# Attention in one slot order: queries projected two slots ahead and transposed one ahead, next head's keys transposed in slot 15

## What was changed

In the general slot, the queries of s + 1 are transposed right behind the early probability transposes of s - 1, and the projection of s + 2 stands behind the second piece of scores. The special order of slot 0 of a head is gone: the next head's keys are transposed in slot 15, behind the last scores, into banks 5 and 6. The work on the next head's keys and values begins one slot earlier (slots 10 to 13 and 14), two more slots run ahead of the first, `nqrs` has four buffers, and the output product waits for the rotation of a query two slots ahead. ACT, DVE and POOL follow in the same order.

```diff
-        KV_PAIRS = dict(zip(range(11, 15), range(4)))
-        K_SCALE = 15
+        KV_PAIRS = dict(zip(range(10, 14), range(4)))
+        K_SCALE = 14
...
             if slot >= 1:
                 turns += [("p", slot - 1, kt) for kt in early(slot - 1)]
+            turns.append(("q", slot + 1))
             for j in range(SET):
-                if j == (2 if tile_of(slot) >= NT // 2 else SET - 1):
-                    turns.append(("q", slot + 1))
+                if j == 2 and slot % STEPS == STEPS - 1:
+                    turns += [("k", slot, m) for m in range(2)]
...
-            return 5 if key[0] == "q" else 6
+            return 5 + key[2] if key[0] == "k" else 5
```

The order on DVE (ACT has the same order, with `exp` for `scale_scores`):

```diff
+                if scored:
                     scale_scores(s, 0)
+                if values:
+                    prob_low(s - 1, early(s - 1))
+                    row_totals(s - 1)
+                if exists(s + 1, last):
+                    query_low(s + 1)
+                if scored:
                     scale_scores(s, 1)
...
                 if scored:
                     scale_scores(s, 2)
+                if exists(s + 2, last):
+                    rope(s + 2)
...
-                if exists(s + 1, last) and big:
-                    query_low(s + 1)
+                if s == STEPS - 1 and not last:
+                    keys_low(g + 1)
```

The order on PE:

```diff
-                    if scored:
-                        scores(s, 0)
-                    if values:
-                        for kt in early(s - 1):
-                            transpose_probs(s - 1, kt)
-                    if exists(s + 1, last):
-                        project(s + 1)
-                    if scored:
-                        scores(s, 1)
-                    if values:
-                        weigh_values(s - 1, 0)
+                if values:
+                    for kt in early(s - 1):
+                        transpose_probs(s - 1, kt)
+                if exists(s + 1, last):
+                    transpose_queries(s + 1)
+                if scored:
+                    scores(s, 1)
+                if exists(s + 2, last):
+                    project(s + 2)
+                if values:
+                    weigh_values(s - 1, 0)
                 if scored:
                     scores(s, 2)
                 if values:
                     weigh_values(s - 1, 1)
                 if scored:
                     scores(s, 3)
-                if exists(s + 1, last) and big:
-                    transpose_queries(s + 1)
+                if s == STEPS - 1 and not last:
+                    transpose_keys(g + 1)
                 if exists(s - 3, last):
                     output(s - 3)
...
-                if exists(s + 1, last) and not big:
-                    transpose_queries(s + 1)
                 if values:
                     weigh_values(s - 1, 3)
...
                 def output(s):
-                    if exists(s + 4, last):
-                        pe.wait_ge(q_rope, g * STEPS + s + 5)
+                    if exists(s + 5, last):
+                        pe.wait_ge(q_rope, g * STEPS + s + 6)
```

More of the change, by code:

```diff
@@ L589, in attention_stage @@
         qsum = sb("qsum", [P, SET * HD])
-        qss, qvar, nqrs = sb("qss", [P, 2, SET]), sb("qvar", [P, 2, SET]), sb("nqrs", [P, 2, SET])
+        qss, qvar, nqrs = sb("qss", [P, 2, SET]), sb("qvar", [P, 2, SET]), sb("nqrs", [P, 4, SET])
         qpow = sb("qpow", [P, SET])
@@ L678, in turn_before @@
             for before in reversed(turns[:turns.index(key)]):
+                if last and before[0] == "k":
+                    continue
                 if bank_of(before) == bank_of(key) and exists(before[1], last):
@@ L806, in queries @@
                     wait(q_pow, g * STEPS + s + 1)
-                    pool.tensor_scalar(nqrs[:, s % 2, :], qpow[:], -1.0, None, ALU.mult).then_inc(q_rs, 1)
+                    pool.tensor_scalar(nqrs[:, s % 4, :], qpow[:], -1.0, None, ALU.mult).then_inc(q_rs, 1)
                 def divide(s):
@@ L826, in slot @@
                 if s < 0:
-                    return queries(0)
+                    return queries(s + 2)
                 if s == K_SCALE and not last:
@@ L831, in slot @@
                     divide(s - 2)
-                if exists(s + 1, last):
-                    queries(s + 1)
-                if exists(s - 2, last):
                     output_high(s - 2)
                     output_low(s - 2)
+                if exists(s + 2, last):
+                    queries(s + 2)
                 if last:
@@ L865, in _ @@
             key_rms(0)
+            slot(0, -2)
             slot(0, -1)
@@ L904, in squares, with keys_high @@
                                        accum_out=qss[:, s % 2, h:h + 1]).then_inc(q_sq, 1)
+                def keys_high(head):
+                    if s > 0:
+                        act.wait_ge(score_mm, g * STEPS * SET + STEPS * SET)
+                    for m in range(2):
+                        act.wait_ge(kT_mm, 2 * head + m + 1)
+                        act.activation(kT_h[:, m * HALF:(m + 1) * HALF], ps[:, 5 + m, :], ACT.Copy).then_inc(kT_hi, 1)
                 def query_high(s):
@@ L928, in prob_high @@
                         act.activation(pT_h[:, u % FBUF, :], turn_bank(("p", s, kt)), ACT.Copy).then_inc(pT_hi, 1)
+                if s < 0:
+                    if s == -2:
+                        squares(0)
+                        keys_high(0)
+                    else:
+                        query_high(0)
+                        squares(1)
+                    return
                 scored, values = exists(s, last), exists(s - 1, last)
-                big = tile_of(s) >= NT // 2
                 if values:
                     prob_high(s - 1, early(s - 1))
[L934 to L938, removed]
-                    if values:
-                        prob_high(s - 1, arrivals(s - 1, 0))
+                if scored:
                     exp(s, 0)
+                if exists(s + 1, last):
+                    query_high(s + 1)
+                if scored:
                     exp(s, 1)
-                else:
-                    if scored:
-                        exp(s, 0)
-                    if exists(s + 1, last):
-                        squares(s + 1)
-                    if scored:
-                        exp(s, 1)
-                    if values:
-                        prob_high(s - 1, arrivals(s - 1, 0))
+                if values:
+                    prob_high(s - 1, arrivals(s - 1, 0))
+                if exists(s + 2, last):
+                    squares(s + 2)
                 if scored:
@@ L955, in slot @@
                     prob_high(s - 1, arrivals(s - 1, 1))
-                if exists(s + 1, last) and big:
-                    query_high(s + 1)
                 if scored:
                     exp(s, 3)
+                if s == STEPS - 1 and not last:
+                    keys_high(g + 1)
                 if values:
@@ L973, in slot @@
                     values_high(g + s // STEPS)
[L975 to L981, removed]
             for p in range(NT // 2):
                 key_squares(0, p, p)
-            first_queries()
+            slot(0, -2)
+            slot(0, -1)
             for s in range(ROT):
@@ L1049, in scale_scores @@
                     dve.tensor_tensor_reduce(out=score_bank(s, hh), in0=score_bank(s, hh), in1=mask[:, S - L:S],
-                                             scale=nqrs[:, s % 2, hh:hh + 1], scalar=-MASKED, op0=ALU.add,
+                                             scale=nqrs[:, s % 4, hh:hh + 1], scalar=-MASKED, op0=ALU.add,
                                              op1=ALU.min, accum_out=nbias[:, s % 2, hh:hh + 1]).then_inc(nbias_done, 1)
@@ L1067, in add_output, with keys_low @@
                     dve.tensor_tensor(x_tok[:, t, :], ps[:, 4, 0:D], x_tok[:, t, :], ALU.add).then_inc(y_done, 1)
[L1069 to L1077, removed]
+                def keys_low(head):
+                    if s > 0:
+                        dve.wait_ge(score_mm, g * STEPS * SET + STEPS * SET)
@@ L1078, in slot @@
                     for m in range(2):
-                        dve.wait_ge(kT_hi, 2 * (g + s // STEPS) + m + 1)
-                        dve.tensor_tensor(kT_l[:, m * HALF:(m + 1) * HALF], ps[:, 2 * m, :],
+                        dve.wait_ge(kT_hi, 2 * head + m + 1)
+                        dve.tensor_tensor(kT_l[:, m * HALF:(m + 1) * HALF], ps[:, 5 + m, :],
                                           kT_h[:, m * HALF:(m + 1) * HALF].bitcast(F32), ALU.subtract)\
                            .then_inc(kT_lo, 1)
-                    if values:
-                        row_totals(s - 1)
-                        prob_low(s - 1, arrivals(s - 1, 0))
@@ L1086, in slot @@
-                    rope(s + 1)
-                    scale_scores(s, 0)
-                    scale_scores(s, 1)
[L1089 to L1102, removed]
+                if s < 0:
+                    if s == -2:
+                        rope(0)
```

(74 more changed lines are left out.)

## The computation

```python
q = rms_norm((x @ Wq).reshape(s, 32, 128))      # 32 query heads
k = rms_norm((x @ Wk).reshape(s, 4, 128))       # 4 key/value heads, 8 query heads share one
v = (x @ Wv).reshape(s, 4, 128)
q, k = rope(q), rope(k)
attn = softmax(causal(q @ k.T * 128 ** -0.5))
x = layernorm(x + (attn @ v).reshape(s, 32 * 128) @ Wo)
```

## Where the time went without the edit

| | |
|---|---|
| time, median of 3 runs | 1373.4 us (1370.34 to 1377.21) |
| time of the profiled execution | 1368.77 us |
| its span | 1367.0 us |
| PE busy | 1237.8 us, 91% of the span |
| PE weight loads busy | 1058.1 us, 77% |
| DVE busy | 957.4 us, 70% |
| ACT busy | 703.8 us, 51% |
| POOL busy | 639.5 us, 47% |
| granted PE clock over the span | 0.95 of full speed |

### One profiled run, no edit

How to read it: one execution, slowest core, us unless ns; L and a number is a source line. 1 busy time by engine, 2 the same in 40 slices (tenths; PEclk the granted TensorE clock), 3 DMA queues, 4 the chain that set the end, 5 groups by cost and what they waited for, 6 DMA issues and landing times. The chain is left out here.

```text
span 1367.0 us, 24666 instructions
## 1 busy us (share of the span) xinstructions
PE 1237.8 (91%) x7168; PEld 1058.1 (77%) x7168; DVE 957.4 (70%) x2046; ACT 703.8 (51%) x1860; POOL 639.5 (47%) x664
## 2 busy tenths in 40 slices
PE   6789869999989999998999998999997899999995
PEld 5657747888877887877878877788886688888885
DVE  3857547666666766666667565776774699999997
ACT  3012236566546656555556554665663455555552
POOL 0500036455644655663656554565543245555552
PEclk9858879999999999999999998999998699999998
DMA  9200101110110111110111101101100211111100
GB/s 281 84 0 1 47 1 24 40 48 16 23 49 17 25 58 24 24 47 16 25 57 25 24 17 47 22 20 24 25 25 17 84 48 46 46 46 46 46 12 31
DMA packets 37039, 53.23 MB, mean 39 GB/s; under 512 B 12368, under 2 KB 21392, under 8 KB 35888
## 3 DMA queue, kind: packets, MB, share of 16 engines
q1 hardware_dynamic: 36912, 51.75, 14.0%
HBM read 50.55 MB, written 1.18 MB: 38 GB/s over the span
## 5 line engine op out<-in xcount | busy, mean ns | idle before, releaser
L1049 DVE CUSTOM_DVE_ANT_0 ps<-ps,a_mask,a_nqrs 128x128 f32<-128x128 f32 (+7 forms) x256 | 207.7, 819 | 134.6 <-PE ps L52 114.8
L918 ACT ACTIVATE a_probs<-ps,a_nbias 128x128 f32<-128x128 f32 (+7 forms) x256 | 190.8, 746 | 200.0 <-DVE a_nbias L1049 199.2
L1061 DVE TENSOR_TENSOR a_pT_l<-ps,a_pT_h 128x512 fp32r<-128x512 f32 x288 | 185.1, 684 | 57.6 <-ACT a_pT_h L928 55.9
L928 ACT ACTIVATE a_pT_h<-ps 128x512 fp32r<-128x512 f32 x288 | 156.1, 600 | 57.1 <-PE ps L1215 57.0
L50 PE MATMUL ps<-a_kT_h,a_qT_h 128*128 128x512 f32 (+3 forms) x384 | 137.4, 358 | 43.8 <-ACT a_probs L918 27.5
L1215 PE MATMUL ps<-ident,a_probs 128*128 128x128 f32 x1152 | 158.0, 279 | 5.7 <-ACT a_probs L918 5.5
L1402 POOL TENSOR_TENSOR m_act_l<-m_act_f,m_act_h 128x512 fp32r<-128x512 f32 x64 | 82.8, 1294 | 146.8 <-ACT m_act_h L1460 146.8
L1215 PEld LDWEIGHTS ps<-ident,a_probs 128*128 128x128 f32 x1152 | 136.3, 144 | 17.3 <-ACT a_probs L918 6.8
L812 POOL TENSOR_TENSOR a_oT<-a_oT,a_recip 128x512 f32<-128x512 f32 x64 | 99.6, 1557 | 95.4 <-ACT a_oT L971 75.4
L50 PEld LDWEIGHTS ps<-a_kT_h,a_qT_h 128*128 128x128 f32 x384 | 73.2, 191 | 82.2 <-ACT a_probs L918 39.4
L52 PE MATMUL ps<-a_kT_h,a_qT_l 128*128 128x512 f32 (+3 forms) x384 | 134.4, 350 | 0.0
(11 more groups left out here) (209 smaller groups left out, 3207.3 us busy)
## 6 DMA issues: line engine op xcount, KB each, us to landing
a_recip<-recip_rows SPq DMA_DIRECT2D x64, 256.0 KB, 3.6
m_raw<-in_m_w SPq DMA_DIRECT2D x32, 385.0 KB, 3.0
a_wset<-in_a_wset SPq DMA_DIRECT2D x8, 1024.0 KB, 5.3
r_xT<-in_xT SPq DMA_DIRECT2D x1, 1024.0 KB, 5.7
x_tok<-in_x SPq DMA_DIRECT2D x1, 1024.0 KB, 9.5
f_quant<-in_f_up_q SPq DMA_DIRECT2D x1, 1024.0 KB, 11.9
f_scale<-in_f_up_scale SPq DMA_DIRECT2D x2, 512.0 KB, 11.6
f_quant<-in_f_down_q SPq DMA_DIRECT2D x1, 1024.0 KB, 13.9
```

The source lines that it names most:

```text
L918: act.activation(probs[:, s % 2, h, 0:L], score_bank(s, h), ACT.Exp, scale=-1.0, bias=nbias[:, s % 2, h:h + 1], accum_out=total[:, s % 2, ...
L928: act.activation(pT_h[:, u % FBUF, :], turn_bank(("p", s, kt)), ACT.Copy).then_inc(pT_hi, 1)
L1049: dve.tensor_tensor_reduce(out=score_bank(s, hh), in0=score_bank(s, hh), in1=mask[:, S - L:S], scale=nqrs[:, s % 2, hh:hh + 1], scalar=-MA ...
L1061: dve.tensor_tensor(pT_l[:, u % FBUF, :], turn_bank(("p", s, kt)), pT_h[:, u % FBUF, :].bitcast(F32), ALU.subtract).then_inc(pT_lo, 1)
```

## Forecast, written ahead of the run

PE was taken to bound the attention, busy 804 of 865 us. The sum was 1373 us before, plus 70 for bank 5, less 40 of idle time won back: about 1400 us, range 1374 to 1430 us.

## Measured

Run time went up by 4.0%.

The changed kernel takes 1427.59 us (median, 1425.04 to 1431.11) beside 1371.87 us before: a ratio of 1.0402, 95% interval 1.0362 to 1.0442. The profiled execution took 1425.04 us, with a span of 1423.1 us.

A forecast was written before the change was run, and what follows sets the result against it.

The forecast's parts named there:

- The wait for bank 5: Attention, queries' transposes: PE waits until ACT and DVE copy the probabilities out; 1.1 us in each of 63 slots, 70 us.
- the long slot that it had read: Long slot in the kernel before's trace: PE went on at 631.88, low copy would end at 633.72, a 1.8 us wait.
- long slots with shorter scores: Long slots with shorter scores and two early units: wait for bank 5 estimated at 1.0 to 1.3 us.
- short slots: Four units transposed, the third in bank 5: copies make 3.3 us against some 2.3 us of transposes, about 1.0 us wait.
- The idle time won back: Attention: about 40 of PE's 61 us of idle time were expected back, by moving waits without adding work.
- Queries transposed a slot early: Attention: this was to end the 8.3 us that PE waits for the low half of the queries.
- The projection, moved between the second and the fourth piece of scores: Attention slots: it was to give the exponentials time; score matmuls waited 27.5 us for them. No separate size given.
- The keys' transposes: Head's start: they were to leave it, where waits are longest; no separate size given.
- the largest waits: PE's waits before: 27.5 us of scores waiting for exponentials and 8.3 us waiting for the queries' low half.
- The wait of the output product for the rotation: Output product: waits for a rotation that DVE does behind the third scaling; not priced, placed in the upper range.

## Afterwards

### Why the prediction was right

The forecast was a slower kernel, at 1400 us within 1374 to 1430; it took 1427.59 us, 27.6 us over the forecast and 2.4 us inside the range.

**The main cause.** In the changed kernel the queries' transposes of a slot come straight behind the early probability transposes, into a PSUM bank (bank 5) from which ACT and DVE must first copy those probabilities, and the projection that used to run in this gap has been moved away. PE waits there 78.4 us in 62 slots, 1.26 us each, and 33.1 us more for a rotation that now ends just ahead of the output product. With the projection alone put back into the gap, its squares and rotation following it, both waits fell to 3.1 and 3.2 us and the time to 1372.8 us, 1.0015 times the kernel before (0.9995 to 1.0035). The two waits lost 105 us there and the time only 54.8, because other waits grew. That the bank is what PE waits for, and not the place of the work, is shown for the short slots by a run in which only the numbers of the banks differed: 38.6 us of this wait were left, and the time fell to 1403.8 us. For the long slots no run changed the bank alone. With the queries' transposes moved behind the second piece of scores, so that PE has work while the bank is copied out, 29.3 us of the whole wait were left, some 4 of them in long slots, and the time fell to 1379.1 us.

**The wait for bank 5, forecast at 70 us.** Right in mechanism and nearly in size. The prediction put 1.8 us on the long slot that it had read, and the changed trace shows 1.65 us in the same place; it put 1.0 to 1.3 us on long slots with shorter scores, which show 0.98 to 1.13 us but for two with 1.44 and 1.94, and 1.0 us on short slots, which show 1.30 to 1.38 us, because the 16 transposes that it took at 2.3 us took 1.94. The chain was added up from single durations (transposes 0.60, high copy 0.60, scaling 1.29, low copy 0.69 us), and none of them changed.

PE does its matmuls in order, so one of them that waits for a bank holds up all behind it, even scores that wait for nothing. The Trainium skill (TensorE: Matmul & The Clock Gate, The mechanism) says that matmuls start and end strictly in program order; this trace agrees, with 1.65 us of standstill ahead of scores that wait for nothing in this bank: put ahead of the transposes, they ran in that time.

**The idle time won back, forecast at 40 us.** It was 47 us. The prediction gave three reasons for it, and each has a share. Queries transposed a slot early were to end the 8.3 us of waiting for their low half, and did. The projection, moved between the second and the fourth piece of scores, was to give the exponentials time: of their 27.5 us, 16.4 us stood in the slots with the two longest tiles, and they went but for 1.0 us; with the projection put back they returned as 25.5 us. The keys' transposes were to leave the head's start: the other 11.1 us stood there and are gone, with 5.5 us that probability transposes waited there for exponentials; in the run with the projection put back, 1.9 of the 11.1 us returned. No run moved the keys' transposes by themselves, so their share of this isn't parted from that of the rest of the new order.

The run with the projection put back was no faster than the kernel before all the same, because the exponentials' wait in the other slots was longer and because 16.5 us of waiting for the queries to leave bank 5 had come in. One reading of the prediction was wrong: it called 27.5 and 8.3 us the largest waits, but 12.9 us of waiting for POOL's sums stood between them, most of it at the attention's start; 3.6 us of it were left.

**The mis-sized terms.** The wait of the output product for the rotation was named and left out of the sum; it was 33.1 us. The trace of the kernel before had the durations for a price: scaling 1.29 us and rotation 0.69 + 0.41 + 0.41 us on DVE, against one piece of scores on PE. The other omission was the clock: PE's busy time in the attention fell from 807.7 to 800.2 us, and the part of it at the lower granted clock fell from 37.3 to 14.3 us. In the kernel before, the first 16 transposes of a head, at 612.4 us behind 1.84 us of waiting, took 3.48 us, with PE's granted clock at 0.81 from 612 to 624 us; in the changed kernel they took 1.94 us at 1.00. With all terms as measured, 1371.9 + 78.4 + 33.1 - 47 - 7.5 = 1428.9 us. The 47 us are themselves what the other terms leave of the attention's growth, so the sum shows that the whole loss lies in the attention, and no more.

**What stays open.** The output's wait was not taken away by itself. A run that put the rotation ahead of the third scaling of scores only exchanged it for a wait of 31.5 us for the squares, which read the same bank, and took 1452.8 us. And the wait for bank 5 is not a cost that can be lifted in one place: with the queries' transposes behind the second piece of scores and bank 5 copied out first, its 78.4 us fell to 4.6, but 24.5 us came back where the next probabilities wait for the queries to leave the bank, and the time stayed at 1376.2 us.

### What to carry to other kernels

A block of matmuls that waits for nothing is filler, and it fills one gap: before moving it to a place where PE waits, read what copies run on other engines while it runs now, because that gap opens again. Where two kinds of data take turns in one bank, put the time of the whole hand-over (transposes, high copy, low copy, and what the copying engines do first) beside the work that PE has in between; here 1.3 us a hand-over came to 78 us. A wait that an edit was meant to remove should be looked up by name afterwards: it may only have changed its releaser.

### What the runs showed of the hardware

The granted clock can cost more than the idle time that goes with it. In the run with the rotation ahead of the scaling, PE's idle time in the attention was 131.2 us beside 129.8 in the changed kernel, but its busy time was 25.6 us longer, about all of the 25.2 us that were lost. There the clock was at its lower level of 1.2 GHz for 62.7 us, with PE busy in 54.8 of them; in the changed kernel for 15.2 us, with PE busy in 14.3. Matmuls of 512 columns started 0.43 us apart at the lower level (525.85 and 526.28 us) and 0.23 us apart at the upper (520.86 and 521.09 us), so the clock accounts for some 19 of the 25.6 us, an estimate from these numbers; the rest stays open.

The length of one standstill doesn't tell whether the clock falls. In that run PE had been busy for 7.85 of 8 us, was busy for 2.70 of the next 4 us and stood still for 1.83 us up to 520.5 us, and the granted clock then fell from 1.00 to 0.50. The kernel before stood still for 2.48 us up to 490.9 us, between stretches of 4 us in which it was busy throughout, and kept 1.00. The changed kernel stood still for 1.94 us up to 746.6 us, was busy for 2.14 us from 742 to 746, and kept 1.00; over its attention, with waits of 0.98 to 1.94 us in 62 slots, it kept 0.99. What made the difference, these runs don't show.
